# Distances kept position-major, replicated in HBM by small transfers and read back as 9 KB rows

## What was changed

The sums of the embeddings stay as they come, one distance per partition with its 8 heads beside each other. From `rel_sum` four transfers write one copy of the extended list to HBM, position-major (two of them repeat an end value 98 times); a fifth, from HBM to HBM, repeats this copy 24 times. Four reads then fetch `dist` as rows of (99 + 197) x 8 floats, 9.4 KB each. In `dist` the 8 heads are now the innermost dimension, so the bias operand of a head has a stride of 8 floats. The two transposes on TensorE and the steps of VectorE that extended the list are gone, with their semaphores. The orders of all five lists are new. The number and kind of the other items are as they were.

```diff
-positions:0.0 new_h:0.0 sum_distances:0.0 new_h:1.0 normalise1:0.0 normalise1:1.0 sum_distances:0.1 w1_low:0.0
-split_lo1:0.0 extend_distances:0.0 new_h:2.0 new_h:3.0 split_lo1:1.0 normalise1:2.0 normalise1:3.0 w1_low:0.1
...
+sum_distances:0.0 positions:0.0 new_h:0.0 sum_distances:0.1 new_h:1.0 normalise1:0.0 normalise1:1.0 w1_low:0.0
+split_lo1:0.0 new_h:2.0 normalise1:2.0 new_h:3.0 split_lo1:1.0 split_lo1:2.0 normalise1:3.0 w1_low:0.1
...
-load_x:0.0 load_x:1.0 first_pos:0.0 first_tok:0.0 first_rel:0.0 first_wv:0.0 load_x:2.0 store_positions:0.0
-load_x:3.0 move_h:0.0 load_positions:3.0 load_positions:2.0 move_h:1.0 first_wq:0.0 first_wk:0.0 move_h:3.0
-write_distances:0.0 load_w2:0.0 load_positions:4.0 read_distances:0.0 load_x:4.0 load_w2:0.1 move_h:2.0
...
+load_x:0.0 first_pos:0.0 first_rel:0.0 first_tok:0.0 load_x:1.0 first_wv:0.0 store_positions:0.0 load_x:2.0
+move_h:0.0 write_distances:0.0 load_positions:2.0 load_x:3.0 load_positions:3.0 move_h:1.0 first_wq:0.0
+first_wk:0.0 load_w2:0.0 read_distances:0.0 load_biases:0.0 load_x:4.0 load_wo:0.0 move_h:3.0 load_positions:5.0
...
 
-SKEWED = 16
-DIST_ROWS = 7 * SKEWED
+SKEWED = 25
+DIST_READS = 4
 W1_SCALE = (float(AD) ** -0.5, 1.0, 1.0)
...
     ext_w = 2 * (SEQ - 1) + 1
-    dist_dram = nc.dram_tensor("dist_ext", (AH, SKEWED, ext_w), F32, kind="Internal").ap()
+    dist_dram = nc.dram_tensor("dist_ext", (SKEWED, 1 + ext_w, AH), F32, kind="Internal").ap()
     pos_flow = nc.dram_tensor("pos_flow", (2 * SEQ, DIM), F32, kind="Internal").ap()
...
 
-        dist = sb("dist", [DIST_ROWS, AH, ROWS + SEQ])
+        dist = sb("dist", [ROWS, ROWS + SEQ, AH])
 
...
         rel_sum = h1b[3][:, 0:2 * AH].rearrange("p (n h) -> p n h", n=2)
-        ext = probt[0][0:AH, :, :].rearrange("p t k -> p (t k)")[:, 0:ext_w]
 
...
         s_rel_sum = sem("s_rel_sum")
-        s_rel_t = sem("s_rel_t")
-        s_ext = sem("s_ext")
         s_ext_out = sem("s_ext_out")
...
 
-                sp.wait_ge(s_ext, 1)
-                sp.dma_start(dist_dram, ext[:, :].unsqueeze(1).to_broadcast([AH, SKEWED, ext_w])).then_inc(s_ext_out, 16)
+                sp.wait_ge(s_rel_sum, 2)
+                first = SEQ - 1 - (MAX_DIST - 1)
+                last = first + 2 * MAX_DIST - 1
+                for a, b, src in ((0, 1 + first, rel_sum[0:1, 0, :].unsqueeze(1).to_broadcast([1, 1 + first, AH])),
+                                  (1 + first, 1 + first + 128, rel_sum[0:128, 0, :]),
+                                  (1 + first + 128, 1 + last, rel_sum[0:REL_1, 1, :]),
+                                  (1 + last, 1 + ext_w, rel_sum[REL_1 - 1:REL_1, 1, :].unsqueeze(1)
+                                   .to_broadcast([1, ext_w - last, AH]))):
+                    dst = dist_dram[0, a:b, :]
+                    if src.shape[0] == 1:
+                        dst = dst.unsqueeze(0)
+                    sp.dma_start(dst, src).then_inc(s_ext_out, 16)
+
             def read_distances():
 
-                sp.wait_ge(s_ext_out, 16)
+                sp.wait_ge(s_ext_out, 4 * 16)
+                sp.dma_start(dist_dram[1:SKEWED, :, :],
+                             dist_dram[0:1, :, :].to_broadcast([SKEWED - 1, 1 + ext_w, AH])).then_inc(s_ext_out, 16)
+                sp.wait_ge(s_ext_out, 5 * 16)
                 for first in range(0, ROWS, SKEWED):
                     n = min(SKEWED, ROWS - first)
-                    src = bass.AP(dist_dram.tensor, SEQ - 1 - ROWS - first,
-                                  [[ext_w - 1, n], [SKEWED * ext_w, AH], [1, ROWS + SEQ]])
-                    sp.dma_start(dist[first:first + n, :, :], src).then_inc(s_dist, 16)
+                    src = bass.AP(dist_dram.tensor, (SEQ - ROWS - first) * AH,
+                                  [[ext_w * AH, n], [1, (ROWS + SEQ) * AH]])
+                    sp.dma_start(dist[first:first + n, :, :].rearrange("p j h -> p (j h)"), src).then_inc(s_dist, 16)
 
...
             warm_up(WARM_UP[0])
-
-            def turn_rel():
-
-                pe.wait_ge(s_rel_sum, 2)
-                nc.tensor.transpose(bank_s[0][0:AH, 0:128], rel_sum[:, 0, :], ident[:, 0:128]).then_inc(s_rel_t, 1)
-                nc.tensor.transpose(bank_s[1][0:AH, 0:REL_1], rel_sum[0:REL_1, 1, :],
-                                    ident[0:REL_1, 0:REL_1]).then_inc(s_rel_t, 1)
 
...
                     keep_warm(a)
-                elif what == "turn_rel":
-                    turn_rel()
                 else:
-                    if what == "warm_up3":
-                        pe.wait_ge(s_ext, 1)
                     warm_up(WARM_UP[int(what[-1])])
...
 
-            step(nc.vector.memset(ext[:, :], 0.0))
             step(nc.vector.memset(gexp[:, :, 4 + ROUTED:], -1.0))
...
                 nc.vector.reduce_sum(rel_sum[rows, n, :], rel_rows[n][rows, :, :], AX.X).then_inc(s_rel_sum, 1)
-
-            def extend_distances():
-
-                first = SEQ - 1 - (MAX_DIST - 1)
-                dve.wait_ge(s_rel_t, 2)
-                ready()
-                step(nc.vector.tensor_copy(ext[:, first:first + 128], bank_s[0][0:AH, 0:128]))
-                step(nc.vector.tensor_copy(ext[:, first + 128:first + 128 + REL_1], bank_s[1][0:AH, 0:REL_1]))
-                ready()
-                step(nc.vector.tensor_scalar(ext[:, 0:first], ext[:, 0:first], ext[:, first:first + 1], None, ALU.add))
-                e = first + 2 * MAX_DIST - 1
-                step(nc.vector.tensor_scalar(ext[:, e:], ext[:, e:], ext[:, e - 1:e], None, ALU.add))
-                ready()
-                nc.vector.tensor_copy(ext[:, e:e + 1], ext[:, e + 1:e + 2]).then_inc(s_ext, 1)
 
...
                     if n == 0:
-                        dve.wait_ge(s_dist, DIST_ROWS // SKEWED * 16)
+                        dve.wait_ge(s_dist, DIST_READS * 16)
                     after(dve, s_pt, n - 3)
                     dve.sem_inc(s_apart, 1)
                     for r in range(TILES):
                         ins = nc.vector.tensor_tensor_reduce(
                             prob[n % 4][:, r, 0:SEQ], bank[0:ROWS, r * COLS:r * COLS + SEQ],
-                            dist[0:ROWS, head.i, (1 - r) * ROWS:(1 - r) * ROWS + SEQ], -1.0, 3.0e38, ALU.add, ALU.min,
+                            dist[:, (1 - r) * ROWS:(1 - r) * ROWS + SEQ, head.i], -1.0, 3.0e38, ALU.add, ALU.min,
                             nm[:, r:r + 1])
...
                     sum_distances(i)
-                elif what == "extend_distances":
-                    extend_distances()
                 elif what == "w1_low":
                     w1_low(i)
                 elif what == "head_means":

```

More of the change, by code:

```diff
@@ L160 @@
 PE_WORK = """
[L161 to L215, removed]
@@ L216 @@
-score:f7.4 turn_p:f7.1 proj:9.0 turn_p:f7.2 score:f7.6 turn_p:f7.3 turn_p:f7.4 mix:f7.0 ft:7.5 turn_p:f7.5
-score:f7.8 mix:f7.2 turn_p:f7.6 mix:f7.4 turn_p:f7.7 score:f7.10 turn_p:f7.8 mix:f7.6 turn_p:f7.9 proj:10.0
-turn_p:f7.10 turn_p:f7.11 mix:f7.8 mix:f7.10 project_first:0.0 proj:11.0 proj:12.0
+tok:0.0 tok:1.0 warm_up2:0.0 x1t:0.0 tok:2.0 tok:3.0 x1t:1.0 x1t:2.0 warm_up3:0.0 x1t:3.0 v1:0.0 v1:0.1 v1:0.2
+v1:0.3 qk1:0.0 qk1:0.1 qk1:0.2 qk1:0.3 score:a0.0 qk1:0.4 qk1:0.5 score:a0.1 qk1:0.6 qk1:0.7 score:a0.2
@@ new lines @@
+score:a0.3 turn_p:a0.0 qk1:0.8 qk1:0.9 score:a0.4 qk1:0.10 turn_p:a0.1 qk1:0.11 score:a0.5 mix:a0.0 tok:4.0
+turn_p:a0.2 score:a0.6 tok:5.0 score:a0.7 turn_p:a0.3 turn_p:a0.4 score:a1.0 mix:a0.1 mix:a0.2 tok:6.0
+turn_p:a0.5 turn_p:a0.6 score:a1.1 mix:a0.3 score:a1.2 mix:a0.4 score:a1.3 turn_p:a0.7 mix:a0.5 mix:a0.6 v1:1.0
+mix:a0.7 v1:1.1 score:a1.4 turn_p:a1.0 out:0.0 turn_p:a1.1 v1:1.2 score:a1.5 v1:1.3 score:a1.6 x1t:4.0 mix:a1.0
+turn_p:a1.2 turn_p:a1.3 x2t:0.0 mix:a1.1 score:a1.7 mix:a1.2 x1t:5.0 qk2:0.0 turn_p:a1.4 turn_p:a1.5 qk2:0.1
@@ new lines @@
+mix:a1.3 v2:0.0 v2:0.1 turn_p:a1.6 x1t:6.0 mix:a1.4 mix:a1.5 turn_p:a1.7 qk2:0.2 mix:a1.6 mix:a1.7 v1:2.0
+qk1:2.0 out:1.0 qk1:2.1 out:2.0 x2t:1.0 score:a2.0 qk1:2.2 qk2:1.0 qk2:1.1 qk1:2.3 qk2:1.2 qk1:2.4 qk1:2.5
+score:a2.1 v1:2.1 qk1:2.6 score:a2.2 qk1:2.7 qk1:2.8 score:a2.3 v2:1.0 v1:2.2 score:a2.4 v2:1.1 qk1:2.9 qk1:2.10
+turn_p:a2.0 turn_p:a2.1 qk1:2.11 v1:2.3 score:a2.5 x2t:2.0 turn_p:a2.2 score:a2.6 score:a2.7 ft:0.0 ft:0.1
+mix:a2.0 turn_p:a2.3 mix:a2.1 qk2:2.0 turn_p:a2.4 score:f0.0 turn_p:a2.5 mix:a2.2 qk2:2.1 qk2:2.2 ft:0.2
@@ new lines @@
+mix:a2.3 score:f0.2 mix:a2.4 ft:0.3 turn_p:a2.6 turn_p:a2.7 tok:7.0 v2:2.0 mix:a2.5 v2:2.1 mix:a2.6 mix:a2.7
+turn_p:f0.0 turn_p:f0.1 score:f0.4 out:3.0 turn_p:f0.2 turn_p:f0.3 v1:3.0 ft:0.4 score:f0.6 mix:f0.0 mix:f0.2
+x2t:3.0 tok:8.0 ft:0.5 turn_p:f0.4 turn_p:f0.5 score:f0.8 turn_p:f0.6 qk2:3.0 qk2:3.1 turn_p:f0.7 score:f0.10
+mix:f0.4 mix:f0.6 qk2:3.2 score:a3.0 turn_p:f0.8 turn_p:f0.9 score:a3.1 turn_p:f0.10 v1:3.1 v1:3.2 score:a3.2
+score:a3.3 v1:3.3 turn_p:f0.11 v2:3.0 v2:3.1 turn_p:a3.0 score:a3.4 score:a3.5 mix:f0.8 mix:f0.10 turn_p:a3.1
@@ new lines @@
```

(45 more changed lines are left out.)

329 lines of the change are left out of this document (165 added, 164 removed).

## What the kernel has to compute

```python
def pos_bias(rel_emb, length):            # rel_emb (8, 199, 96, 1)
    emb_sum = rel_emb[..., 0].sum(axis=-1)
    pos = jnp.arange(length)
    rel = pos[None, :] - pos[:, None]
    idx = jnp.clip(rel, -99, 99) + 99
    return emb_sum[:, idx]                # (8, 197, 197)

h = patches @ W + b, with a class token, + pos_embed
x = layernorm(h)
logits = (x @ w_q) @ (x @ w_k).T * 96 ** -0.5
h = h + softmax(logits + pos_bias(rel_emb, 197)) @ (x @ w_v) @ w_o
h = h + gated_attention(layernorm(h))     # q and k normalised, top-2 gates, proj
```

## Where the time went without the edit

| what | value |
|---|---|
| time, median of 3 | 518.33 us (517.67 to 522.16) |
| the profiled execution | 519.98 us; span of its slowest core 518.2 us |
| spans of the eight cores | 512.5 to 518.2 us |
| PE (TensorE matmul) busy | 498.3 us, 96% of the span |
| ACT (ScalarE) busy | 395.8 us, 76% |
| DVE (VectorE) busy | 347.5 us, 67% |
| POOL (GpSimd) busy | 241.9 us, 47% |
| DMA moved | 28.18 MB, mean 54 GB/s |

### Its profile

One profiled execution on the slowest core, in us unless ns is written; L12 is line 12 of the kernel. 1 busy time (PEld: TensorE's weight loads), 2 busy tenths in 40 slices (PEclk: granted clock), 3 DMA queues, 4 the chain that ended last, 5 costly groups with the idle time before them and its releaser, 6 DMA issues.

```text
span 518.2 us, 11288 instructions; the slowest of 8 cores (512.5 to 518.2 us)
## 1 busy us (share of the span) xinstructions
PE 498.3 (96%) x3491; PEld 440.4 (85%) x3491; DVE 347.5 (67%) x1193; ACT 395.8 (76%) x1320; POOL 241.9 (47%) x255
## 2 busy tenths in 40 slices
PE   4977999999999999999999999999999999999897
PEld 4956999989898998899998898889998797787676
DVE  0672688467587967655567867565589856979752
ACT  0256897668977798578977897888987896867893
POOL 6000776326345833244255825244266623865352
PEclk8899899999999999999999999999999999999999
DMA  8699232012004111220001010030000200201200
...
DMA packets 15896, 28.18 MB, mean 54 GB/s; under 512 B 1920, under 2 KB 9667, under 8 KB 15644
## 3 DMA queue, kind: packets, MB, share of 16 engines
...
## 4 chain that ended last, share of the span: by engine, by line
PE 80%; DMA 7%; DVE 5%; POOL 3%; issue 2%; SPq 1%; ACT 1%; DVEq 0%; POOLq 0%; ACTq 0%
PE bank_q L992 16%; PE bank_t L1138 10%; PE bank_c L1160 8%; PE bank_s L1127 7%; PE bank_q L1067 7%; PE bank_s L1116 7%; PE bank_c L1172 6%; PE bank_q L971 5%; PE bank_q L1086 5%; PE bank_q L1003 5%; PE bank_q L1080 4%; DMA dist<-dist_ext 2%; DMA wtok<-in_tok_w 2%; POOL prob L1758 2%; POOL ss L1752 1%
## 5 line engine op out<-in xcount | busy, mean ns | idle before, releaser
L1758 POOL TENSOR_TENSOR prob<-prob,by_row 99x394 f32<-99x394 f32 x160 | 142.6, 897 | 199.8 <-DVE by_row L1635 108.5
L1285 ACT ACTIVATE prob<-bank_s,by_row 99x197 f32<-99x197 f32 x192 | 79.8, 433 | 18.9 <-DVE by_row L1621 17.9
L1295 ACT ACTIVATE probt<-bank_t 99x396 f32<-99x396 f32 x160 | 75.8, 507 | 16.1 <-PE bank_t L1138 12.5
L1138 PEld LDWEIGHTS bank_t<-ident,prob 99*99 99x99 f32 x640 | 71.3, 166 | 10.0 <-issue 5.1
L1138 PE MATMUL bank_t<-ident,prob 99*99 99x99 f32 x640 | 78.4, 254 | 0.3 <-POOL prob L1758 0.2
L1752 POOL TENSOR_TENSOR ss<-ss,eps_pow 128x12 f32<-128x12 f32 (+2 forms) x26 | 59.0, 2272 | 25.9 <-DVE ss L1533 25.9
L1621 DVE TENSOR_REDUCE by_row<-bank_s 99x2 f32<-99x394 f32 x96 | 51.0, 562 | 25.4 <-PE bank_s L1127 25.0
L1285 ACT ACTIVATE prob<-prob,by_row 99x197 f32<-99x197 f32 x128 | 57.7, 457 | 10.9 <-DVE by_row L1613 10.6
L1613 DVE CUSTOM_DVE_ANT_0 prob<-bank_s,dist 99x197 f32<-99x197 f32 x128 | 41.1, 360 | 28.0 <-PE bank_s L1116 11.4
L1273 ACT ACTIVATE turned_qk<-bank_q,aff 128x197 f32<-128x197 f32 x96 | 44.4, 517 | 9.4 <-PE bank_q L1080 6.5
L1160 PE MATMUL bank_c<-probt,values 99*96 99x197 f32 (+1 forms) x256 | 49.6, 330 | 0.0
...
...
## 6 DMA issues: line engine op xcount, KB each, us to landing
...
```

Of the source, the lines that this page charges most:

```text
L1138: ins = nc.tensor.transpose(bank_t[n % BANKS_T][0:ROWS, kt_ * COLS + r * ROWS:kt_ * COLS + (r + 1) * ROWS], prob[n % 4][:, r, TILE_AT[kt_] ...
L1285: ins = nc.scalar.activation(prob[n % 4][:, r, 0:SEQ], a, ACT.Exp, bias=negmax[n % 4][:, r:r + 1], scale=-1.0 if head.att else 1.0, accum_ ...
L1295: nc.scalar.activation(probt[n % PROBTS][:, :, :].rearrange("p a n -> p (a n)"), bank_t[n % BANKS_T][0:ROWS, 0:2 * COLS], ACT.Copy).then_i ...
L1758: nc.gpsimd.tensor_tensor(pr, pr, rec[n % 4][:, :].unsqueeze(2).to_broadcast([ROWS, TILES, SEQ]), ALU.mult).then_inc(s_prob, 1)
```

## A guess before measuring

The prediction took TensorE to bound the kernel, with gain only before 60 us: 518.3 - 3.5 (earlier bias) + 1 (later token weights) - 0.8 (new orders) = 515.0 us, range 509 to 522.

## Timing with the edit

Change in run time: +1.2%.

The kernel became slower: 525.70 us (median of 6 runs, 524.77 to 526.41) against 520.28 us for the kernel before, run beside it. The ratio is 1.0117, with a 95% interval of 1.0086 to 1.0147. The profiled execution took 525.58 us; its slowest core, core 2, has a span of 523.8 us.

The account below looks back on a forecast made before the run.

Parts of the forecast that it names:

- The bias would land 5 to 9 us earlier: Start: summing embeddings first, no PSUM round trip and 9.4 KB reads land the bias 5 to 9 us earlier.
- forecast gain of 3.5 us: Before 60 us: the gain taken for the earlier bias, 3.5 us out of at most about 4.5.
- strongest way to the other side: VectorE's biased step, at eight-float stride, goes from 359 to 600 ns: 31 us more, end near 525 us; slower chance 0.16.
- TensorE is full from 60 us on: From 60 us TensorE hardly idles, busy 40.0 of 40 us to 100, so the gain is capped by the start.
- The cap of 4.5 us from idle time and clock at the start: TensorE, 40 to 60 us: 2.8 us idle plus about 1.7 us of lowered clock limit the gain to about 4.5.
- The token weights would land about 1 us later: Start: 597 KB of embeddings precede the token weights in place of 384 KB of pixels, costing about 1 us.
- The new orders would bring 0.8 us elsewhere: Outside the distances' path: new orders move work within a full TensorE, allowed a gain of 0.8 us.

## Review

### Why the prediction was wrong

It forecast 515.0 us, in a range of 509 to 522, a gain of 3.3 us; the kernel went from 520.28 to 525.70 us, ratio 1.0117 (1.0086 to 1.0147). The cause is two prices of the change, each of about half the loss: the ratios that part them have intervals of some 0.3 points to either side, too wide to say which is the larger. One is that VectorE reads the bias at a stride of eight floats, which made its step 511 ns instead of 359: with the bias read side by side out of the same tile (other heads' numbers, as much of them) and nothing else changed, the kernel took 522.69 us, ratio 1.0051. The other is that the bias is fetched in transfers of 25, 25, 25 and 24 rows, which few DMA engines carry: with 16 rows in each (and 15 copies in HBM instead of 24) the kernel took 522.43 us, ratio 1.0064. With both taken away the ratio was 0.9986 (0.9968 to 1.0004), the kernel before.

- The bias would land 5 to 9 us earlier. This step failed, and the sum with it, since all of the forecast gain of 3.5 us rested on it. In the median of the cores the bias landed at 47.5 us, 2.3 us later than before (45.2). The estimate added up what was taken away (the round trip through TensorE and VectorE, the short rows) and gave no price to what came instead. The sums are written out from 17.8 us on, where the old write was issued at 26.0; but the transfer that makes the copies comes behind six loads of weights and biases and was issued at 25.7. It then took 9.8 us, where the old write took 7.1. The reads took 12.0 us from the first issue to the last landing, as before, in spite of rows eight times as long.
- Why the reads weren't faster. Packets of 9,472 bytes had a median of 433 ns and those of 1,184 bytes of 166 ns (core 2), so that all 99 of the first kept DMA engines for 58.4 us in sum and all 792 of the second for 131.1 us. But few engines worked on them: five packets of the four reads started within 0.1 us and the sixth 1.0 us later, where sixteen started within 0.25 us when each read had 16 rows. The semaphore of the four reads was raised 31 times, which fits one rise at issue and 5 engines for each of three reads, and one and 12 for the fourth; that of the old seven reads was raised 100 times, which fits 16 engines for each of six, and 3 engines and one rise at issue for the seventh. The Trainium skill, in "DMA: Bandwidth & Descriptors", section "Why a DMA increments its semaphore by 16 and not by 1", says that a transfer uses the largest number of engines up to 16 that divides the slowest dimension of both sides, and that the engines left out are made up for at once. The 31 and the 100 agree with it. If the three reads use the same five engines, 15 packets stand in line on each, 6.5 us at 433 ns, an estimate. Reads of 16 rows landed 2.1 us sooner, 0.5 us of which is that their copies landed sooner, and gave back 0.53%. With sixteen under way a packet took 1,201 ns in the median, and 112 of them 117.3 us in sum. So the long rows save less of the engines' time than the 58.4 us suggest: 1.05 us a row of the bias there, against 1.32 us for the same row in its eight pieces of 1,184 bytes.
- The stride as the strongest way to the other side. It was named, with 600 ns a step, 31 us more of VectorE and a kernel of 525 us, and slower by over 1% was given a chance of 0.16; it happened. The step took 511 ns, and 128 of them kept VectorE busy 60.9 us instead of 41.1. The mechanism was right and its size was too high: 19.8 us more of VectorE cost 3.4 us of the kernel (0.66%), where 31 us were to cost 7 to 10. That the kernel came out at 525.70 us, beside the 525 named there, is luck: half of the loss has the other cause. The kernel before, with the stride alone put in, had a ratio of 1.0071 (1.0038 to 1.0104). The Trainium skill, in "SBUF — State Buffer", section "Door 1: The DMA port swizzle", speaks of lines of 16 bytes and of a penalty for each access that enters a new one. Eight floats are 32 bytes, so each float would lie in a line of its own. The step took 0.77 ns more an element (152 ns over 197): the trace agrees as far as one stride can show it, and no other was tried.
- TensorE is full from 60 us on, so that only the start would count. This is half true. TensorE was full and its work was unchanged, but the loss grew from 3.0 us at the first biased score to 6.5 us at the last head. The growth goes with the stride: with the bias read side by side in the new kernel the first score came 0.2 us sooner and the last head 4.8 us sooner. A longer step on an engine that is 67% busy still reached the end. Through which wait it does so was not isolated.
- The cap of 4.5 us from idle time and clock at the start wasn't put to the test, since no run had the bias earlier than the kernel before. But it was read from the slowest core. In the median of the eight, TensorE was busy 9.09 us of 40 to 50 and 10.0 of 50 to 60, both at a clock of 1.00: 0.9 us idle there and no lowered clock, where the forecast counted 2.8 us idle and 1.7 us of clock. In the other direction the first score came 3.0 us later, with TensorE busy 7.87 us of 40 to 50 and a clock of 0.83 in 50 to 60 (medians).
- The token weights would land about 1 us later, behind the embeddings. On the slowest cores they didn't: the chain leaves them at 11.50 us (3.51 + 7.99) instead of 11.65 (2.61 + 9.04). In the median of the cores they landed at 11.5 us instead of 11.2, so the term was 0.3 us and not 1.
- The new orders would bring 0.8 us elsewhere, within a full TensorE. With the old lists of the four compute engines in the new kernel the ratio was 1.0195 (1.0128 to 1.0263), 0.8% above the kernel after with an interval that overlaps. In the traces the first biased score came 3.1 us later with the old lists and the last head 3.2 us later. So the new orders save some 3 us at the start, where VectorE sums the embeddings sooner, and nothing that shows elsewhere. They soften the loss; they don't make it.
- The times of the start were read from one core, the slowest. There the bias landed at 48.0 us and VectorE stood 11.0 us; the median of the cores had it at 45.2. It overstated what was to be won by some 3 us.

The sum by the runs: 0.66% for the stride and 0.53% for the few engines are 1.19%, against the measured 1.17%; with both taken away in one kernel the ratio fell by 1.31 points. The three agree within the intervals. What remains within the noise is the difference of the two paths, whose ends lie within 1 us of each other (first biased score at 46.2 us without both prices, 45.3 before).
